# Mask rows that share an operand with four heads' queries, in a gated cross-attention and FFN kernel on eight cores

## The edit

The activations `qh` get two copies ("sides"). In each, 64 partitions hold the queries of four heads of a group, and the other 64 hold the mask minus one. `km` holds in the rows of the other side an identity scaled by the mask's weight, so that one matmul of 256 columns gives scores and mask at once; the matmul of `bT` against `both` is gone from `scores_for_max` in all units, and from `first_scores` in units 0 and 1. `mr` and `hot`, the operands of the maxima, carry the low part of the mask. In units 2 and 3 `scores` keeps its mask matmul. ScalarE fills the mask rows and the identities, and each split of queries is four instructions of 64 partitions instead of two of 128. The first two units of x are normalised by VectorE instead of ScalarE, and the first x is turned, split and projected in two halves that lie in two banks. The mask is loaded twice as tall, in two parts, the first after the bundle of keys, which now holds the packed constants too. The orders on all engines change.

```diff
-        qh, ql = sb("qh", [P, KT, T], F32R), sb("ql", [P, KT, T], F32R)
+        qh, ql = sb("qh", [P, U, SIDES, KT, T], F32R), sb("ql", [P, SIDES, KT, T], F32R)
...
+        def q_ps(n, g):
+            return fb[1][:, 0:T] if n == 0 and g == 1 else mx[:, g * T:(g + 1) * T]
...
+        def mask_rows(side):
+            return side_rows(1 - side)
+
+        def side_heads(side):
+            return slice(side * SH, (side + 1) * SH)
...
-            sp.dma_start(bt[:, :], maskT).then_inc(m_in, DMA)
             sp.dma_start(kb_raw[:, :], kbundle).then_inc(k_in, DMA)
-            sp.dma_start(packed[:, :], pack).then_inc(pack_in, DMA)
+            load_mask(0)
...
             def keys_high(b):
-                for g in range(KT):
-                    pool.wait_ge(kh_done, g + 1)
-                    keys_by_head(km[:, b, g, :, :], kh[:, g, b, :]).then_inc(km_done, 1)
-
-            def keys_low(b):
-                for g in range(KT):
+                for side in range(SIDES):
+                    pool.wait_ge(kh_done, KT)
+                    if side == 0:
+                        pool.wait_ge(clear_done, 4)
+                    else:
+                        pool.wait_ge(km_done, SIDES * b + 1)
+                    r, h = side_rows(side), side_heads(side)
+                    pool.tensor_tensor(km[r, b, :, h, :], kh[r, :, b, :].bitcast(F32).unsqueeze(2).to_broadcast([SK, KT, SH, SK]),
+                                       hm[r, h].unsqueeze(1).unsqueeze(3).to_broadcast([SK, KT, SH, SK]), ALU.mult).then_inc(km_done, 1)
...
+            first_rstd_x(0)
+            pool.memset(vv[:, :, :, :, :], 0.0).then_inc(clear_done, 1)
+            pool.memset(mr[:, :, :].bitcast(F32), 0.0).then_inc(clear_done, 1)
             keys_high(0)
...
+            def mask_one_hot():
+                act.wait_ge(both_done, 1)
+                act.activation(hot[0:SK, :, :], both[0:SK, 0, :].unsqueeze(1).to_broadcast([SK, H, SK]), ACT.Copy).then_inc(one_hot, 1)
+
+            def keys_one_hot(b):
+                act.wait_ge(both_done, 1)
+                for side in range(SIDES):
+                    r, h = mask_rows(side), side_heads(side)
+                    act.activation(km[r, b, :, h, :], both[r, 0, :].unsqueeze(1).unsqueeze(1).to_broadcast([SK, KT, SH, SK]),
+                                   ACT.Copy).then_inc(km_one, 1)
...
-            def bias_high(i, part):
-                act.wait_ge(bt_done, i + 1)
-                act.activation(bT[0:SK, part], bt[:, part], ACT.Copy).then_inc(bT_hi, 1)
+            def mask_high(u):
+                act.wait_ge(m_in[by_batch(u)], DMA)
+                for side in range(SIDES):
+                    r = mask_rows(side)
+                    act.activation(qh[r, u, side, :, :], bt[r, cols(u)].unsqueeze(1).to_broadcast([SK, KT, T]), ACT.Identity,
+                                   bias=minus[r, 0:1]).then_inc(qm_done.sem, 1)
...
+            def first_split_x():
+                for k in range(KT):
+                    xT_full.wait(act, 0, k)
+                    act.activation(xh[:, k, :], x_ps(0, k), ACT.Copy).then_inc(xh_done.sem, 1)
...
+                    for side in range(SIDES):
+                        r = side_rows(side)
+                        act.activation(qh[r, n, side, g, :], q_ps(n, g)[r, :], ACT.Identity, bias=bq_c[r, g:g + 1]
+                                       ).then_inc(qh_done.sem, 1)
...
+            keys_one_hot(0)
             one_hot_heads()
             queries_weight_high()
-            normalize_x(0)
-            bias_high(0, early_cols)
-            split_x(0)
+            first_split_x()
             keys_high(0)
             keys_high(1)
+            mask_high(0)
+            split_queries(0)
+            mask_one_hot()
             tanh_gates()
-            split_queries(0)
             values_out()
+            first_rows(0)
             wi_high(0)
-            normalize_x(1)
-            first_rows(0)
-            probabilities(0, 0)
+            probabilities(0, 0, 1)
             split_x(1)
-            probabilities(0, 1, 2, 3)
+            probabilities(0, 2, 3)
+            mask_high(1)
+            split_queries(1)
             normalize_x(2)
-            split_queries(1)
             wi_high(1)
-            bias_high(1, later_cols)
-            split_x(2)
             gate_weight_high()
             lowrank_weight()
+            split_x(2)
             first_rows(1)
+            keys_one_hot(1)
+            probabilities(1, 0, 1, 2, 3)
...
-                        qh_done.wait(pe, u, g)
-                    if u % PARTS == 0 and t == 0:
-                        pe.wait_ge(km_done, KT * by_batch(u) + g + 1)
-                    if u % PARTS == 0 and i == 0:
-                        pe.wait_ge(bT_done, by_batch(u) + 1)
-                        pe.wait_ge(both_done, 1)
-                    out = smax_ps(u, i)
-                    pe.matmul(out, qh[:, g, t * P:(t + 1) * P], km[:, by_batch(u), g, :, :].rearrange("p h k -> p (h k)"),
-                              start=True, stop=False)
-                    pe.matmul(out, bT[:, cols(u, t)], both[:, 0, :].unsqueeze(1).to_broadcast([P, HT, SK]),
-                              start=False, stop=True).then_inc(smax_full.sem, 1)
+                        qh_done.wait(pe, u, SIDES * g + SIDES - 1)
+                    if i == 0:
+                        qm_done.wait(pe, u)
+                        pe.wait_ge(km_one, SIDES * (by_batch(u) + 1))
+                        pe.wait_ge(km_done, SIDES * (by_batch(u) + 1))
+                    out, q = smax_ps(u, i), slice(t * P, (t + 1) * P)
+                    for side in range(SIDES):
+                        last = pe.matmul(out[:, side * T:(side + 1) * T], qh[:, u, side, g, q],
+                                         km[:, by_batch(u), g, side_heads(side), :].rearrange("p h k -> p (h k)"), start=True, stop=True)
+                    last.then_inc(smax_full.sem, 1)
...
-                    add_bias(fb[i], u)
...
-                        pe.matmul(out, k_hi, qh[:, g, :], start=False, stop=False)
-                        pe.matmul(out, k_hi, ql[:, g, :], start=False, stop=False)
-                        pe.matmul(out, k_lo, qh[:, g, :], start=False, stop=False)
+                        pe.matmul(out, k_hi, qh[:, u, side, g, :], start=j % 2 == 0, stop=False)
+                        pe.matmul(out, k_hi, ql[:, side, g, :], start=False, stop=False)
+                        pe.matmul(out, k_lo, qh[:, u, side, g, :], start=False, stop=False)
...
             queries(0, 0, 1)
+            scores_for_max(0, 0, 1, 2, 3)
             batch_values()
-            scores_for_max(0, 0, 1, 2, 3)
             first_scores(0, 0, 1)
             turn_max(0)
             first_scores(0, 2)
             turn_x(1)
             first_scores(0, 3)
             first_maxima(0, 2, 3)
+            first_values(0, 0, 0, 1)
             queries(1, 0, 1)
-            first_values(0, 0, 0, 1, 2, 3)
-            scores_for_max(1, 0, 1)
+            first_values(0, 0, 2, 3)
+            first_values(0, 1, 0, 1, 2, 3)
+            scores_for_max(1, 0, 1, 2, 3)
             turn_x(2)
-            scores_for_max(1, 2, 3)
-            first_values(0, 1, 0, 1, 2, 3)
             first_scores(1, 0, 1)
             turn_max(1)
             first_scores(1, 2, 3)
             first_maxima(1, 0, 1, 2, 3)
-            first_values(1, 0, 0, 1)
+            first_values(1, 0, 0)
+            queries(2, 0, 1)
+            first_values(1, 0, 1, 2, 3)
             turn_x1(0)
-            queries(2, 0)
-            first_values(1, 0, 2, 3)
-            queries(2, 1)
             first_values(1, 1, 0, 1)
+            pT_done.wait(pe, 1)
+            keep_warm(fb[3], 3)
             gate(0, 0)
             gate(0, 1)
-            for i in range(0, FT, 2):
-                hidden_base(0, i)
+            hidden_base(0, 0)
+            hidden_base(0, 2)
+            first_values(1, 1, 2)
+            hidden_base(0, 4)
             turn_lowrank(0)
-            first_values(1, 1, 2, 3)
+            first_values(1, 1, 3)
+            hidden_base(0, 6)
...
-            def mask_bias(part):
-                dve.wait_ge(m_in, DMA)
-                dve.tensor_scalar(bt[:, part], bt[:, part], 1.0, MASKED, ALU.subtract, ALU.mult).then_inc(bt_done, 1)
-
-            def bias_low(i, part):
-                dve.wait_ge(bT_hi, i + 1)
-                dve.tensor_tensor(bT[SK:2 * SK, part], bt[:, part], bT[0:SK, part].bitcast(F32), ALU.subtract).then_inc(bT_done, 1)
+            def mask_low(u):
+                dve.wait_ge(clear_done, 4)
+                qm_done.wait(dve, u)
+                dve.scalar_tensor_tensor(mr[0:SK, u, :], bt[0:SK, cols(u)], 1.0, qh[0:SK, u, 1, 0, :].bitcast(F32), ALU.subtract, ALU.subtract
+                                         ).then_inc(ml_done, 1)
...
+            def normalize_x(n):
+                rstd1.wait(dve, n)
+                xT_full.wait(dve, n - 1)
+                for t in range(NT):
```

(120 more changed lines are left out.)

133 lines of the change are left out of this document (77 added, 56 removed).

## The computation

```python
def _L0_xattn_ref(...):
    q = _split_heads(hidden_states_query @ Wq.T + bq)
    k = _split_heads(hidden_states_key @ Wk.T + bk)
    v = _split_heads(hidden_states_key @ Wv.T + bv)
    scores = jnp.einsum('bhqd,bhkd->bhqk', q * scale, k)
    scores = scores + ((1.0 - attention_mask) * -10000.0)[:, None, :, :]
    probs = jax.nn.softmax(scores, axis=-1)
    ctx = jnp.einsum('bhqk,bhkd->bhqd', probs, v)
...
def _L0_ffn_ref(...):
    top1 = jnp.argmax(jax.nn.softmax(x @ gate_W.T + gate_b), axis=-1)
    base = jnp.einsum('bsd,fd->bsf', x, wi_W) + wi_b
    for i in range(lora_A.shape[0]):
        lora = jnp.einsum('bsr,fr->bsf', jnp.einsum('bsd,rd->bsr', x, lora_A[i]), lora_B[i])
        expert_out = jnp.einsum('bsf,df->bsd', jax.nn.relu(base + lora), wo_W) + wo_b
        out = out + (top1 == i)[..., None] * expert_out
...
x = x + tanh(g_xattn) * _L0_xattn_ref(_layernorm(x), ctx_1024, mask, ...)
x = x + tanh(g_ffn) * _L0_ffn_ref(_layernorm(x), ...)
```

## Where the time went without the edit

| | before |
|---|---|
| median of 3 runs | 120.39 us (120.28 to 120.77) |
| the profiled execution's own time | 120.83 us |
| its span, slowest core (core 1) | 119.1 us |
| the other cores' spans | 117.3 to 118.1 us |
| granted TensorE clock, core 1 / the others | 0.985 / 0.997 to 1.000 |
| TensorE matmuls busy | 111.1 us (93%), 827 matmuls |
| VectorE, ScalarE, GpSimd busy | 62.3, 53.1, 40.7 us |

### One profiled run, no edit

How to read it: one execution, slowest core, us unless ns; L and a number is a source line. 1 busy time by engine, 2 the same in 40 slices (tenths; PEclk the granted TensorE clock), 3 DMA queues, 4 the chain that set the end, 5 groups by cost and what they waited for, 6 DMA issues and landing times.

```text
span 119.1 us, 2199 instructions; the slowest of 8 cores (117.3 to 119.1 us)
## 1 busy us (share of the span) xinstructions
PE 111.1 (93%) x827; PEld 103.8 (87%) x827; DVE 62.3 (52%) x181; ACT 53.1 (45%) x98; POOL 40.7 (34%) x80
## 2 busy tenths in 40 slices
PE   4958999999997999999999999999999998999991
PEld 3737879999987988889899999899999998899990
DVE  3318385249941397986813088766223915823311
ACT  7636285987187503473943222547522252024200
POOL 6524939219779990623500003500000152000000
PEclk9996799999999999999999999999999999999999
DMA  3999978200021144200100024411010000110011
GB/s 92 172 287 362 229 156 240 116 0 3 11 55 40 37 97 102 66 0 6 44 0 0 6 55 100 110 43 44 0 50 0 0 0 24 29 44 0 0 44 44
DMA packets 5964, 8.06 MB, mean 68 GB/s; under 512 B 1055, under 2 KB 4512, under 8 KB 5826
## 3 DMA queue, kind: packets, MB, share of 16 engines
q1 hardware_dynamic: 5954, 7.93, 25.0%
HBM read 4.91 MB, written 1.05 MB: 50 GB/s over the span
## 4 chain that ended last, share of the span: by engine, by line
PE 64%; DVE 15%; ACT 6%; DMA 6%; issue 3%; POOL 2%; SPq 1%; ACTq 0%; POOLq 0%; DVEq 0%
DMA bt<-maskT 6%; PE fb L823 5%; PE fb L796 5%; PE fb L825 5%; PE fb L824 5%; PE fb L797 5%; PE fb L798 5%; PE sc L747 4%; PE sc L736 3%; PE fb L805 3%; PE mx L632 2%; PE sc L657 2%; PE sc L659 2%; DVE sc L1010 2%; PE mx L633 2%
## 5 line engine op out<-in xcount | busy, mean ns | idle before, releaser
L1075 DVE SCALAR_TENSOR_TENSOR hl<-fb,hh 128x512 fp32r<-128x512 f32 x16 | 11.0, 686 | 16.2 <-ACT hh L523 16.2
L823 PE MATMUL fb<-wo,hh 128*128 128x256 f32 x64 | 18.7, 292 | 0.4 <-DVE hl L1075 0.4
L523 ACT ACTIVATE hh<-fb 128x512 fp32r<-128x512 f32 x16 | 9.5, 596 | 20.6 <-PE fb L805 20.6
L796 PE MATMUL fb<-x1h,wi 128*128 128x256 f32 x64 | 18.5, 288 | 0.0
L825 PE MATMUL fb<-wo,hl 128*128 128x256 f32 x64 | 18.0, 281 | 0.0
L824 PE MATMUL fb<-wo,hh 128*128 128x256 f32 x64 | 18.0, 281 | 0.0
L797 PE MATMUL fb<-x1l,wi 128*128 128x256 f32 x64 | 18.0, 281 | 0.0
L798 PE MATMUL fb<-x1h,wi 128*128 128x256 f32 x64 | 17.9, 280 | 0.0
L343 POOL TENSOR_TENSOR ve<-mv,eps 128x2 f32<-128x2 f32 x3 | 0.6, 200 | 36.5 <-DVE mv L1038 36.5
L823 PEld LDWEIGHTS fb<-wo,hh 128*128 128x128 f32 x64 | 12.0, 188 | 0.8 <-DVE hl L1075 0.6
L824 PEld LDWEIGHTS fb<-wo,hh 128*128 128x128 f32 x64 | 12.1, 189 | 0.1
(11 more groups left out here) (146 smaller groups left out, 272.1 us busy)
## 6 DMA issues: line engine op xcount, KB each, us to landing
xt<-x SPq DMA_DIRECT2D x4, 256.0 KB, 8.5
wi_raw<-wiT SPq DMA_DIRECT2D x2, 512.0 KB, 8.7
wo_raw<-woT SPq DMA_DIRECT2D x1, 1024.0 KB, 14.8
qs<-qh SPq DMA_DIRECT2D x16, 64.0 KB, 2.0
y<-x SPq DMA_DIRECT2D x8, 128.0 KB, 1.7
qs<-ql SPq DMA_DIRECT2D x8, 64.0 KB, 2.0
lb_raw<-lowT SPq DMA_DIRECT2D x1, 392.0 KB
kb_raw<-kbundle SPq DMA_DIRECT2D x1, 384.0 KB, 6.9
```

Source lines behind the costliest of these rows:

```text
L523: act.activation(hh[:, 2 * i:2 * i + 2, :], pairs_of(fb[i]), ACT.Relu).then_inc(hh_done.sem, 1)
L796: pe.matmul(out, wi[:, 0, k, c], x1h[:, f % 2, k, :], start=k == 0, stop=False)
L823: pe.matmul(o, hh[:, i, c], wo[:, i, 0, :], start=i == 0, stop=False)
L1075: dve.scalar_tensor_tensor(hl[:, 2 * i:2 * i + 2, :], pairs_of(fb[i]), 0.0, hh[:, 2 * i:2 * i + 2, :].bitcast(F32), ALU.max, ALU.subtract) ...
```

## On the chip

| | before | after |
|---|---|---|
| median | 120.47 us (120.28 to 120.77, 4 runs) | 122.79 us (122.67 to 122.92, 4 runs) |
| ratio to before | | 1.02, 95% interval 1.0167 to 1.0233 |
| the profiled execution's own time, its span | 120.83, 119.1 us | 122.92, 121.2 us |
| cores at a clock of 0.995 or more | 117.3 to 118.1 us | 118.0 us |
| the other cores | 119.1 us (one) | 119.6 to 121.2 us (six) |

What follows compares the result with a forecast made beforehand. The prediction took TensorE to bound the kernel nearly everywhere, except at the front and in gaps left by the residual and routing chain. It summed 2.0 + 3.0 - 0.3 = 4.7 us gained, so 115.7 us, range 113.2 to 118.6 us.

Steps and rivals of the forecast that it cites:

- The front: Start of the kernel: first projection starts near 9.3 us instead of 11.14; 2.0 us gained, including some low clock avoided.
- The low clock: At the front: part of the granted clock of 0.62 is avoided, counted within the 2.0 us gained there.
- The removed matmuls: Units 0 to 3: mask matmuls of 0.23 us each go; 3.0 of the 5.5 us saved should count.
- The extra instructions: ScalarE and VectorE: more, smaller instructions; identities and mask fills about 8 us on ScalarE, mostly with room; 0.3 us lost.
- The way to the other side: Units 0 and 1: added work delays exponentials and query splits, TensorE waits, clock falls; about 122 us; slower given 0.08.

## Looking back

### Why the prediction was wrong

The main cause of the slowdown is the division of the query splits: it costs 4.2 us on a core at full clock and eats the whole gain, and the wait that it makes in the front lets the clock of most cores fall, for about 3 us more on the slowest. To place four heads' queries and the mask rows side by side, the change writes the queries of each group by two instructions of 64 partitions where one of 128 did before, on ScalarE and again on VectorE. An instruction of half the height costs as much as a whole one: 469 ns for 64x256 against 471 ns for 128x256 on ScalarE, 483 against 479 ns on VectorE. And four in a row run without overlap where two in a row overlapped a little: 1.95 us for the four on ScalarE against 0.84 us for the two, 2.03 against 0.88 us on VectorE. With the splits undivided and all else of the change in place (the mask left out of the matmuls' result) the kernel took 116.19 us in place of 122.79. Leaving the mask out is not what gained. With it left out but the splits of units 1 to 3 still divided, a core at full clock took 101.9 us from the first scores for exponentials to the end, as in the changed kernel, and with only unit 0 still divided those scores came at 16.1 us, as in the changed kernel.

That the height does not count agrees, for VectorE, with what the Trainium skill says on the page "DVE: scalar operands, raw-bit mode, write accounting and state across instructions", in its introduction: an instruction works in lockstep across all 128 partitions. For the lost overlap on VectorE, the Trainium skill, page "VectorE: DVE Perf Modes", section "Two Vector instructions with no wait between them", says that an instruction whose operands start in another quadrant of partitions than the last ones is held until all earlier ones have finished. The halves alternate between partitions 0 and 64, and the rows agree: 0.51 us from start to start in the four, where one takes 0.48 us, and 0.40 us in the pair of whole ones.

Point by point:

- **The front: forecast 2.0 us gained.** The start of the first projection was forecast for 9.3 us and came at 9.65, so the mask was taken out of the way as said. But the comparison was with 11.14 us on the slowest core, whose clock was low and whose chain ran through the mask. Four of the eight cores of before, at full clock, start the projection at 10.32 us, with the mask load off their chain; three others at full clock at 10.9 to 11.1 us. Then the gain was used up: the mask fills (1.47 us) and four query splits (1.9 us) on ScalarE came behind one another, from 10.23 to 13.55 us, beside `km` on GpSimd (10.29 to 12.5 us). The first tile for maxima started at 12.66 us and the next at 13.69, when the queries of the second group were split. The first scores for exponentials came at 16.12 us, against 15.52 us on the four cores and 16.1 to 16.3 on the three. With the splits undivided they came at 15.33 us, held by GpSimd until 12.65 us, and that already has the gain of four removed matmuls in it. The step took the slowest core for all of them, and the end of one wait for the end of the stage.
- **The low clock: forecast to be partly avoided.** It got worse. TensorE was busy for only 1.1 of 3 us between 11 and 14 us. In four executions 20 of 32 cores then dropped to half clock, 16 of them to a mean of about 0.97; the slowest ran at 0.52 from 14 to 21 us. In 32 executions of the kernel before it was 45 of 256 cores, 40 of them at a mean of 0.982 to 0.986. The slowest core sets the time, so one core is enough: 121.2 against 118.0 us. With the splits of unit 0 undivided 8 of 80 cores lost clock, and the time was 120.09 us.
- **The removed matmuls: forecast 3.0 of 5.5 us.** The size was about right, but only with the splits undivided. Two tiles took 0.47 in place of 0.93 us, and from the first scores for exponentials to the end a core at full clock took 98.5 us in place of 101.9, a gain of 3.4 us. No run parts the removed matmuls from the new orders in it. With the splits divided the same stretch took 101.9 us again. The whole kernel with undivided splits came to 116.19 us, near the forecast 115.7 us, with more gained behind the front and less in it than the sum had.
- **The extra instructions: forecast 0.3 us lost.** This is the step that failed most. The estimate of 8 us for fills and identities on ScalarE was good (5.8 + 2.5 us), and those do little harm where they lie. But it counted only these, by busy time, and asked where ScalarE had room. The query splits are fewer microseconds in sum, and they stand between a projection and everything that reads the queries or needs their bank, on two engines one after the other. They cost 4.2 us on cores at full clock (0.8 us by unit 0, 3.4 us by units 1 to 3, each measured alone), and up to 3 us more through the clock: 6.6 us where 0.3 was taken off.
- **The way to the other side.** The prediction named it: delayed query splits, TensorE waiting at hand-overs, the clock falling again, about 122 us. It gave that outcome 8 in 100 and left the splits out of its sum, though the trace of before had their price: a split of 128x256 took 479 ns on VectorE, the diff doubled their number in the chain, and half the height was no sign of half the time, since ScalarE took 631 ns for the mask's conversion of 64x512 and 596 ns for an instruction of 128x512 in the FFN.

The sum: at full clock the changed kernel would have been about 113.8 us a core with undivided splits, and is 118.0 us, half a microsecond over the 117.5 us that is typical of cores of before. The slowest core lies 3.0 us above that (121.0 us), all of it clock, since the cores at full clock agree within 0.1 us. Before, the slowest lay 1.3 us above the typical one (118.8 us). About 0.6 us of these are clock, by the fall from 120.61 to 120.0 us when unread matmuls filled the front of the kernel before; the rest is the late start of the front on some cores. 0.5 + 3.0 - 1.3 = 2.2 us, of the 2.3 us measured.

What stays open: how much the mask and identity fills cost by themselves was not measured, only that with them in place and the splits undivided the kernel takes 116.19 us. Why the clock fell on 20 of the 32 cores and not on the others is not shown either. That ScalarE loses its overlap for the same reason as VectorE was not tested either.

### What to carry to other kernels

Price an instruction on ScalarE or VectorE by its columns and not by its rows: a layout that cuts one instruction into two of half the partitions doubles its time, and a little more if the halves alternate in their start partition. Before crediting matmuls saved on a busy TensorE, count the pieces that the new layout adds between a matmul's result and its next reader, in each unit; here 5.5 us of matmuls were bought with 2.3 us more on that path in a unit (3.98 against 1.72 us in unit 1). Look at the chains of several cores and not only of the slowest: the mask load that was to be saved was on two of eight. When a wait on TensorE shrinks in one place and grows in another, look at the clock of every core, since the slowest of eight sets the time.

### What the runs showed of the hardware

- The clock fell on some cores and not on others behind the same work. On cores 7 and 5 of the changed kernel the matmuls from 8.22 us on start within 0.02 us of each other, TensorE was busy for 1.09 and 1.10 of 3 us between 11 and 14 us, and the longest wait there was 1.34 us. The granted clock was then 1.00 and 0.52.
- How deep a fall goes differs: mean clocks near 0.985 (1.1 to 1.6 us on a core) and near 0.970 (about 2.9 us) come up side by side in one execution.
- Unread matmuls cost time where they stand behind a wait and not in it: two of 128x512 in line after the wait for the queries put off the next tiles from 14.17 to 14.62 us, and cores at full clock took 118.5 in place of 118.0 us.
- ScalarE takes 0.72 us for 64x512 with a bias operand in SBUF, where the copy without one takes 0.63 us (721 and 630 ns, 91 ns apart). The Trainium skill, page "ScalarE: Activation LUTs", section "What ACT_TABLE_LOAD costs", gives about 93 ns for each such operand; the rows agree.
